# A causal attention and feed-forward block: row maxima in blocks of 4 heads by 32 queries, and 32x32 turns on VectorE

### What does this kernel compute?

```
x: (16, 512, 256) float32, H = 16 heads, KVH = 4 key/value heads, DH = 16
xn   = layernorm(x)
q, k, v = xn @ Wq.T, xn @ Wk.T, xn @ Wv.T        # q: 16 heads, k and v: 4 heads, each used by 4 query heads
s    = q @ k.T * DH**-0.5 + causal(-inf above the diagonal)
o    = softmax(s) @ v                             # per head
x    = x + layernorm(o @ Wo.T)
f    = layernorm(x) @ weight.T + pooled(layernorm(x)) @ disha    # pooled: sum over 4 groups of 64 features
out  = x + layernorm(f)
```

### What was edited?

Units 2 to 7 take their maxima in blocks: ScalarE first copies a unit's stacked queries into `QP`, where 128 columns are 4 heads by 32 queries, and a matmul of query block j runs over 128 qt + 32 (j+1) keys in place of 128 (qt+1) (units 0 and 1 stay by head). The number of maxima steps stays at 16 for a unit. The turned maxima, the turned result and the result turned back are now made by VectorE in 32x32 blocks (`nc.vector.transpose`), the result straight from PSUM; TensorE's turns and ScalarE's copies of all three are gone. The rows of Wo are permuted on the host to match. The turned maxima are written by four DMAs for a unit. GpSimd's share of the first layer norm adds a negated mean in place of subtracting, and the constants are made in another order. All order tables and the bank string are new.

```diff
+BLOCKED = [2, 3, 4, 5, 6, 7]
...
+    def keys_of(u, j):
+        b, qt = UNIT_AT[u]
+        return P * qt + QB * (j + 1) if u in BLOCKED else P * (qt + 1)
...
-                sp.dma_start(QS[MAX_ROW:P:MAX_STEP, b, :, P * qt:P * (qt + 1)].bitcast(F32),
-                             mT_sb[:, u, :]).then_inc(m_stacked[u], 16)
+                for k in range(HG):
+                    t0 = P * qt + QB * k
+                    if u in BLOCKED:
+                        sp.dma_start(QS[MAX_ROW:P:MAX_STEP, b, TG * k:TG * (k + 1), P * qt:P * (qt + 1)].bitcast(F32),
+                                     mT_sb[2 * H * k:2 * H * k + 4 * TG, u, :]).then_inc(m_stacked[u], 16)
+                    else:
+                        sp.dma_start(QS[MAX_ROW:P:MAX_STEP, b, :, t0:t0 + QB].bitcast(F32),
+                                     mT_sb[2 * H * k:2 * H * (k + 1), u, 0:QB]).then_inc(m_stacked[u], 16)
...
+                for k, j in part:
+                    w = keys_of(u, j)
+                    if u in BLOCKED:
+                        queries = QP[row:row + TILE, u % 2, k, j, :]
+                    else:
+                        queries = QS[row:row + TILE, b, k, P * qt:P * (qt + 1)]
+                    last = nc.tensor.matmul(bank("max", n)[:, at_column:at_column + w], queries,
+                                            KS[row:row + TILE, b, k % TG, 0:w], start=True, stop=True,
+                                            skip_group_check=True)
...
-                nc.tensor.transpose(bank("turn_m", u)[:, 0:P], msplit[:, u % 2, :], identf[:]).then_inc(mT_in_psum, 1)
...
-                for h in range(HG):
-                    last = nc.tensor.transpose(bank("turn_o", u)[:, P * h:P * (h + 1)],
-                                               oT_raw[:, u % KEEP, P * h:P * (h + 1)], identf[:])
-                last.then_inc(o_turned, 1)
...
-                for c in range(NC):
-                    last = nc.tensor.transpose(bank("turn_o_normed", u)[:, P * c:P * (c + 1)],
-                                               o_sb[:, u % KEEP, P * c:P * (c + 1)], identf[:])
-                last.then_inc(oT_in_psum, 1)
...
+            def block_q(u):
+                b, qt = UNIT_AT[u]
+                act.wait_ge(q_stacked[PART_OF[u]], 16 * len(Q_PART))
...
+                for i in range(TG):
+                    last = nc.scalar.copy(QP[:, u % 2, i].rearrange("p j (h t) -> p h j t", h=HG),
+                                          QS[:, b, i:TH:TG, P * qt:P * (qt + 1)].bitcast(F32).rearrange(
+                                              "p h (j t) -> p h j t", j=HG))
+                last.then_inc(q_blocked, 1)
...
+            def turn_m(u):
+                n = P if u in BLOCKED else QB
+                dve.wait_ge(m_split, u + 1)
+                nc.vector.transpose(mT_sb[:, u, 0:n], msplit[:, u % 2, 0:n]).then_inc(mT_ready, 1)
+
+            def turn_o(u):
+                dve.wait_ge(pv_done, FIRST[u + 1] // KVH)
+                if u >= KEEP:
+                    dve.wait_ge(o_normed, u - KEEP + 1)
+                nc.vector.transpose(o_turned_sb[:, u % KEEP, :], bank("pv", u)[:]).then_inc(o_turned, 1)
...
+            def turn_back(u):
+                dve.wait_ge(o_normed, u + 1)
+                if u >= KEEP:
+                    dve.wait_ge(y_in_psum, u - KEEP + 1)
+                nc.vector.transpose(oT[:, u % KEEP].rearrange("p c (j t) -> p c j t", j=HG),
+                                    o_sb[:, u % KEEP, :].rearrange("p (j c x) -> p j c x", j=HG, c=NC)).then_inc(oT_ready, 1)
```

More of the change, by code:

```diff
@@ L30 @@
[L30 to L36, removed]
@@ L37 @@
-    "ffn": dict(enumerate([1900, 3100, 7300, 7906, 7906, 7907, 7908, 7908], 0)),
+    "max_tile": dict(enumerate([-996, -996, -996, -995, -995, -995, -995, -995, -995, -993, -993, -992, -992, -992, -992, -992,
[5 rows of a table added]
+    "pv": dict(enumerate([600, 1102, 1300, 2000, 2200, 2500, 3500, 3700, 3900, 4300, 4800, 5100, 5400, 6000, 7000, 7000, 7000,
+        7900, 7900, 7901], 0)),
+    "transpose_x": dict(enumerate([-1000, -999, -997, -994], 0)),
+    "project_kv": dict(enumerate([-1000, -998, -992, 900], 0)),
@@ L38 @@
+    "project_q": dict(enumerate([-1000, -999, -995, -993], 0)),
+    "turn_v": dict(enumerate([200, 300, 1101, 2900], 0)),
+    "wf_means": dict(enumerate([-996], 0)),
+    "out_project": dict(enumerate([1100, 2300, 4600, 6600, 7900, 7902, 7902, 7904], 0)),
+    "turn_x2": dict(enumerate([1300, 6600, 7501, 7901, 7903, 7904, 7905, 7906], 0)),
+    "ffn": dict(enumerate([1600, 7500, 7900, 7902, 7904, 7905, 7906, 7906], 0)),
 }
 ACT_AT = {
-    "copy_mT": dict(enumerate([-995, 100, 1000, 2200, 3301, 5000, 6100, 6600], 0)),
@@ L49 @@
[L49 to L54, removed]
+    "block_q": dict(enumerate([-994, -993, 1101, 2200, 3700, 4600], 0)),
@@ new lines @@
+    "copy_xT": dict(enumerate([-1000, -998, -996, -995], 0)),
+    "high_k": dict(enumerate([-1000, -996, 500, 1000], 0)),
+    "high_q": dict(enumerate([-999, -997, -994, -992], 0)),
+    "keep_v": dict(enumerate([-1000, -997, 301, 900], 0)),
+    "keep_q": dict(enumerate([-998, -995, -993], 1)),
+    "take_v": dict(enumerate([100, 300, 1200, 2900], 0)),
+    "ln2_squares": dict(enumerate([1000, 2300, 5100, 6800, 7901, 7904, 7904], 0)),
+    "ln2_scale": dict(enumerate([1100, 2500, 5400], 0)),
@@ L55 @@
+    "ln3_squares": dict(enumerate([1200, 4800, 7000, 7901, 7904, 7906, 7908, 7909], 0)),
+    "copy_x2T": dict(enumerate([1200, 6800, 7800, 7903, 7905, 7905, 7907], 0)),
+    "ln4_squares": dict(enumerate([1600, 7900, 7902, 7904, 7906, 7908, 7909], 0)),
+    "scale_f": dict(enumerate([2100, 7901], 0)),
 }
 DVE_AT = {
-    "ln1_stats": dict(enumerate([-1000, -999, -999, -998], 0)),
-    "ln1_var": dict(enumerate([-1000, -999, -999, -996], 0)),
-    "ln1_apply": dict(enumerate([-1000, -997], 0)),
@@ L70 @@
-    "copy_x2T": dict(enumerate([8705], 7)),
-    "ln4_var": dict(enumerate([8706], 7)),
-    "finish_last": dict(enumerate([8703, 8704, 8705, 8705, 8706, 8706], 2)),
+    "ln1_stats": dict(enumerate([-1000, -998, -997, -995], 0)),
+    "ln1_var": dict(enumerate([-1000, -998, -996, -994], 0)),
+    "ln1_apply": dict(enumerate([-999, -997], 0)),
+    "low_k": dict(enumerate([-996], 0)),
+    "low_q": dict(enumerate([-994], 0)),
+    "sum_wf": dict(enumerate([-995], 0)),
+    "wo_rows": dict(enumerate([-994], 0)),
@@ new lines @@
+    "wf_rows": dict(enumerate([-994], 0)),
+    "wf_columns": dict(enumerate([600], 0)),
+    "block_causal": dict(enumerate([-1000], 0)),
+    "turn_m": dict(enumerate([700, 1300, 2801, 4401, 5901, 7701, 8400, 8700], 0)),
+    "turn_o": dict(enumerate([2600, 3800, 5900, 7000, 8500, 8700, 8704, 8705], 0)),
+    "invert_z": dict(enumerate([2700, 4200, 6300, 7700, 8501, 8701, 8704, 8705], 0)),
+    "norm_o": dict(enumerate([2800, 4400, 6700, 8100, 8700, 8703, 8704, 8705], 0)),
+    "turn_back": dict(enumerate([2801, 4500, 6800, 8500, 8702, 8704, 8704, 8706], 0)),
@@ L73 @@
+    "ln2_var": dict(enumerate([8708], 7)),
+    "ln2_apply": dict(enumerate([8701, 8705, 8707, 8707, 8709], 3)),
+    "copy_x2T": dict(enumerate([8709], 7)),
+    "ln4_var": dict(enumerate([8710], 7)),
+    "finish_last": dict(enumerate([8706, 8708, 8709, 8709, 8710, 8710], 2)),
 }
 POOL_AT = {
[L75 to L78, removed]
@@ L87 @@
-    "finish_out": dict(enumerate([1500, 2500], 0)),
+    "ln1_rstd": dict(enumerate([-998, -996, -994, -991], 0)),
+    "neg_mean": dict(enumerate([-996, -995, -995, -992], 0)),
+    "ln1_apply": dict(enumerate([-993, -988], 2)),
+    "low_k": dict(enumerate([-990, 700, 701], 1)),
+    "low_q": dict(enumerate([-991, -987, -986], 1)),
+    "mask_causal": dict(enumerate([-999], 0)),
+    "ones_v": dict(enumerate([-997], 0)),
+    "ones_k": dict(enumerate([-1000, -989], 0)),
+    "zero_q": dict(enumerate([-998, -996, -994, -990], 0)),
@@ L88 @@
+    "split_max": dict(enumerate([-988, -987, 500, 1100, 1500, 1901, 1902, 2301], 0)),
+    "ln2_rstd": dict(enumerate([700, 1101, 1901, 2301, 3101, 3103, 3103, 3105], 0)),
+    "ln2_apply": dict(enumerate([700, 1300, 2300], 0)),
+    "slack4": dict(enumerate([800, 2300, 2500, 3103, 3104, 3106, 3107, 3107], 0)),
+    "ln4_rstd": dict(enumerate([1100, 3100, 3102, 3103, 3105, 3106, 3107, 3107], 0)),
+    "finish_out": dict(enumerate([1900, 3101], 0)),
 }
 SP_AT = {
-    "stack_high_k": dict(enumerate([0, 4, 5, 8], 0)),
@@ L91 @@
[L91 to L94, removed]
+    "stack_high_k": dict(enumerate([0, 3, 6, 7], 0)),
+    "stack_low_k": dict(enumerate([0, 2, 7, 7], 0)),
+    "stack_high_q": dict(enumerate([0, 1, 5, 6], 0)),
+    "stack_low_q": dict(enumerate([0, 3, 4, 5], 0)),
+    "stack2_high_q": dict(enumerate([0], 0)),
     "stack2_low_q": dict(enumerate([0], 0)),
-    "stack_m": dict(enumerate([4, 5, 9, 10, 10, 10, 10, 10], 0)),
@@ L105 @@
+    "5602164257061452670142573016450713645071364507123654107256142756142756134275163402765314025361402573"
+    "61257036457120437"
 )
 KEEP_AT = {'transpose_x': {0: 12}}
+BLOCKED = [2, 3, 4, 5, 6, 7]
```

(151 more changed lines are left out.)

118 lines of the change are left out of this document (31 added, 87 removed), and 10 rows, old and new, of the table PE_AT.

### What does the profiler show before the change?

The page is one execution under the profiler, slowest core; times in us unless marked ns, Lnnn a source line. Parts: engine busy times, 40 slices in busy tenths (PEclk is TensorE's granted clock), DMA queues, the critical chain, the costliest instruction groups (busy, mean ns, idle before and its releaser), DMA issues.

```text
span 103.3 us, 2221 instructions; the slowest of 8 cores (103.0 to 103.3 us)
## 1 busy us (share of the span) xinstructions
PE 94.5 (91%) x595; PEld 55.7 (54%) x595; DVE 77.9 (75%) x328; ACT 77.1 (75%) x186; POOL 63.2 (61%) x133
## 2 busy tenths in 40 slices
PE   4989698997999999999999899999999999999910
PEld 1338477973745735663457433644453646688800
DVE  3367999999799999999998668987982220458571
ACT  3952435262958859999899899999998999688810
POOL 7765989992678379435883217510741849268870
PEclk9999999999999999999999999999999999999995
DMA  2978466343154800200000000000000110000232
GB/s 52 296 188 253 113 190 217 100 128 79 25 202 125 294 6 3 102 6 6 0 0 0 4 9 0 3 0 6 0 10 6 57 51 0 0 0 13 69 127 102
DMA packets 8219, 7.34 MB, mean 71 GB/s; under 512 B 784, under 2 KB 7952, under 8 KB 8208
## 3 DMA queue, kind: packets, MB, share of 16 engines
q1 hardware_dynamic: 7920, 6.95, 22.2%
q10 hardware_dynamic: 288, 0.26, 0.8%
HBM read 2.10 MB, written 1.05 MB: 30 GB/s over the span
## 4 chain that ended last, share of the span: by engine, by line
PE 61%; DMA 10%; ACT 8%; SPq 6%; issue 5%; POOL 3%; DVE 2%; POOLq 1%; ACTq 0%
PE ps_bank L632 16%; PE ps_bank L616 11%; PE ps_bank L598 9%; DMA dish_sb<-dish 6%; PE ps_bank L659 6%; PE ps_bank L677 4%; ACT PT L772 4%; ACT ln_squares L791 4%; PE ps_bank L641 4%; SPq L359 3%; DMA QS<-q_split 2%; DMA KS<-k_split 2%; PE ps_bank L649 2%; POOL ln_rstd L1033 2%; PE ps_bank L551 2%
## 5 line engine op out<-in xcount | busy, mean ns | idle before, releaser
L902 DVE CUSTOM_DVE_ANT_0 masked_scores<-ps_bank,causal 128x128 bf16<-128x128 f32 (+3 forms) x128 | 54.0, 486 | 4.3 <-PE ps_bank L598 4.2
L772 ACT ACTIVATE PT<-ps_bank 128x512 f32<-128x512 f32 x80 | 42.2, 606 | 2.2 <-PE ps_bank L616 1.7
L1102 POOL TENSOR_SCALAR_AFFINE_SELECT PT<-PT 128x512 f32<-128x512 f32 x32 | 19.6, 634 | 12.7 <-ACT PT L772 12.6
L598 PE MATMUL ps_bank<-KS,QS 64*128 64x128 f32 (+3 forms) x128 | 22.3, 353 | 1.0 <-DMA KS<-k_split 0.7
L616 PE MATMUL ps_bank<-QS,KS 64*128 64x512 f32 x80 | 20.8, 434 | 0.0
L632 PE MATMUL ps_bank<-PT,V 128*32 128x512 f32 x160 | 20.3, 601 | 0.1
L598 PEld LDWEIGHTS ps_bank<-KS,QS 64*128 64x128 f32 x128 | 13.3, 185 | 8.9 <-DVE m_raw L902 3.3
L616 PEld LDWEIGHTS ps_bank<-QS,KS 64*128 64x128 f32 x80 | 10.5, 184 | 6.0 <-DVE m_raw L902 1.9
L1033 POOL TENSOR_TENSOR ln_rstd<-ln_veps,powexp 128x1 f32<-128x1 f32 (+1 forms) x20 | 11.8, 590 | 1.7 <-POOL ln_veps L1039 0.2
L902 DVE DVE_READ_ACCUMULATOR2_ANT m_raw<- 128x1 f32 x128 | 10.6, 82 | 0.0
L911 DVE RECIPROCAL rz<-ps_bank 128x16 f32<-128x16 f32 x8 | 2.0, 255 | 9.5 <-PE ps_bank L641 9.5
(11 more groups left out here) (84 smaller groups left out, 129.1 us busy)
## 6 DMA issues: line engine op xcount, KB each, us to landing
QS<-q_split SPq DMA_DIRECT2D x9, 256.0 KB, 2.6
block_out<-xhat SPq DMA_DIRECT2D x8, 128.0 KB, 1.9
x_sb<-x SPq DMA_DIRECT2D x7, 128.0 KB, 5.0
KS<-k_split SPq DMA_DIRECT2D x12, 64.0 KB, 2.1
QS<-q_split SPq DMA_DIRECT2D x6, 128.0 KB, 2.2
wout_sb<-wout SPq DMA_DIRECT2D x1, 512.0 KB, 5.9
wqkv_sb<-wqkv SPq DMA_DIRECT2D x1, 256.0 KB, 3.3
x_sb<-x ACTq DMA_DIRECT2D x1, 128.0 KB, 2.9
```

Source lines behind the costliest of these rows:

```text
L598: last = nc.tensor.matmul(bank("max", n)[:, w * i:w * (i + 1)], QS[row:row + TILE, b, s, P * qt:P * (qt + 1)], KS[row:row + TILE, b, s % T ...
L772: nc.scalar.activation(PT[:, s % RING, :], bank("s", s)[:], ACT.Exp).then_inc(exp_done, 1)
L902: nc.vector.tensor_tensor_reduce(out=masked_scores[:, done % 3, 0:w], in0=bank("max", n)[:, w * i:w * (i + 1)], in1=causal[:, S - w:S], sc ...
L1102: nc.gpsimd.affine_select(out=v, in_=v, compare_op=ALU.is_ge, fill=0.0, base=0, pattern=[[0, HG], [1, P]], channel_multiplier=-1).then_inc ...
```

### How fast was the old version?

| | before |
|---|---|
| device time, 3 runs | 104.92 us median (104.83 to 105.07) |
| span of the profiled execution, first to last instruction, slowest core | 103.3 us (the eight cores: 103.0 to 103.3) |
| TensorE matmul (PE) busy | 94.5 us, 91% |
| VectorE (DVE) busy | 77.9 us, 75% |
| ScalarE (ACT) busy | 77.1 us, 75% |
| GpSimd (POOL) busy | 63.2 us, 61% |
| 80 exponentials on ACT | 42.2 us, 606 ns each |
| 128 mask-and-maximum steps on DVE, and reading each result | 54.0 us and 10.6 us |
| 128 matmuls for the maxima on PE | 22.3 us |
| ACT copies: 8 of a unit's result, 7 of it turned back, 8 of turned maxima | 4.7, 2.6 and 2.0 us |
| chain that ended last | PE 61%, DMA 10%, ACT 8% of the span |

### Faster or slower?

Change in run time: +1.6%.

The changed kernel took 106.61 us (median of 6 runs, 106.09 to 107.42) against 105.03 us before (6 runs, 104.83 to 105.24): a ratio of 1.0161, 95% interval 1.0124 to 1.0199, so about 1.6% slower. 100.2 us was forecast. The metric is the slowest core. Ratios leave out runs in which one die (cores 0 to 3 or 4 to 7) as a whole ended over 1% later than the other at a lower clock, or that took over 1.5% more than the same kernel's fastest run. Two of these six are left by that; the medians over all runs are 1.5% apart.

What follows compares the result with a forecast made beforehand. TensorE was taken as busy almost throughout from 30 us, with VectorE (30 to 40 us) then ScalarE (from 50 us) nearly full beside it. 104.9 - 3.5 - 1.2 gave about 100.2 us, range 97.0 to 103.8.

Steps and rivals of the forecast that it cites:

- TensorE sheds 12.8 us: Whole kernel: TensorE loses turns of 5.0, 3.0 and about 2.3 us, plus 2.5 of 22.3 us of maxima matmuls.
- VectorE gets about 5 us heavier: Whole kernel: VectorE saves 4.8 us on maxima columns, gains 10.5 us of turns, and stands at about 83 us.
- ScalarE gets 2.2 us lighter: Whole kernel: ScalarE loses copies of 4.7, 2.6 and 2.0 us and gains twelve block copies, 7.1 us.
- Nothing, or a loss of 1 us, before 45 us: Up to 45 us: VectorE is full, so no gain is expected, perhaps a loss of 1 us.
- 3 to 4 us from the exponentials on: From 45 us: ScalarE and TensorE set the pace, and ScalarE's mostly late lightening gives 3 to 4 us.
- 1 to 1.5 us in the tail: Tail: result to projection passes one engine in place of three, two turns and a copy fewer, gaining 1 to 1.5 us.
- The strongest way to the other side: Around maxima and first exponentials: full VectorE, costlier turns, four DMAs and block copies delay; ends near 106.5 us; slower 0.12.

### Why was the prediction wrong?

**The main cause.** The changed kernel leaves TensorE thinner work between 22 and 32 us (7.90 to 8.48 us busy on its eight cores against 9.32 to 10.00 before), and on some cores (six of eight in one profiled run of it, four of eight in another) its granted clock then falls to half, 0.50, for 3 to 10 us. Such a core ends up to 4.1 us later than one that keeps its clock (104.3 against 100.2 us in one execution, and all eight cores of the kernel before end at 103.0 to 103.3 us), and the slowest of eight sets the time. With 13 dummy matmuls in the waits of that stretch, and one wait that keeps GpSimd from running under a VectorE step, all cores kept their clock and ended at 101.2 to 102.2 us in the profiled run, and in four of six runs the kernel was faster than before, by a ratio of 0.9885 (0.9862 to 0.9909). With that GpSimd wait and no dummies one core still fell to 0.50 and ended at 104.7 us, and ten runs lay between 104.05 and 110.22 us, median 106.38 us. The Trainium skill says, on the page "TensorE: Matmul & The Clock Gate", section "Part 1: The HAM clock gate", "the default state is throttled, and activity releases the throttle"; the traces agree in part: the fall on the slowest core came in a microsecond with 0.08 us of matmuls, but its clock then stayed at 0.50 for nine microseconds in which TensorE was busy all the time, and a core with a gap of 0.93 us at the same place kept its clock.

**Step by step.**

- *TensorE sheds 12.8 us.* Wrong: it shed 4.3 us on a core with full clock (94.5 to 90.2). The turns went as counted, 10.3 us, but the maxima's matmuls rose from 22.3 to 23.6 us in place of falling by 2.5: with 32 columns one takes 236 ns on that core and with 128 columns 288 ns, so shorter key ranges save little, and of the saving 9.0 us is left. The other 4.7 us is spread over matmuls whose number did not change (the 80 score tiles 20.8 to 21.5 us, the 160 with V 20.3 to 20.7 us, and smaller groups); what made them longer is open.
- *VectorE gets about 5 us heavier.* Right: 77.9 to 83.2 us, though the terms given for it, 10.5 less 4.8 us, make 5.7. The three turns cost 11.2 us where 10.5 was estimated, the maxima lost 4.5 us, and the division, now reading from SBUF in strides, went from 425 to 583 ns.
- *ScalarE gets 2.2 us lighter.* Right: 77.1 to 75.2 us; the twelve block copies took 7.0 us.
- *Nothing, or a loss of 1 us, before 45 us.* This is the step that failed, doubly. The first exponential started at 27.6 us in place of 25.7 even on the core that ended first, a loss of 1.9 us (27.5 to 28.7 us on the eight cores, 25.4 to 25.7 before). And, which decided the outcome, it was taken for granted that a lighter TensorE works at the same clock: the warning had been in view, since TensorE's busy share is what was to be cut, yet neither the sum nor a rival had the clock in it. This term, put at nothing, was worth up to 4.1 us of the slowest core's span.
- *3 to 4 us from the exponentials on, 1 to 1.5 us in the tail.* Right on a core that kept its clock: from the first to the last exponential 60.0 us became 56.1, and from the start of the last exponential to the end 17.6 us became 16.5. The reason given for the tail was not quite so: from a unit's result to its projection two copies are gone, and both turns are still made, by VectorE. With the 1.9 us lost ahead that is -1.9 + 3.9 + 1.1 = 3.1 us, just the difference between 103.3 and 100.2 us of span. Between 40 and 80 us ScalarE is busy 39.3 of 40 us there, and TensorE 39.8; which of the two sets the pace was not tested.
- *The strongest way to the other side: VectorE too full, and four DMAs and block copies holding up the first exponentials, 106.5 us.* The time is almost met, by luck: part of the mechanism is seen (the late first exponential, and waits of 0.7 us for a block copy and 0.9 us for the four DMAs, that help to thin the stretch), but VectorE is not what made the kernel slower. With all of it in place and the clock held, the kernel is 1.15% faster in four of six runs.

**Four DMAs for one.** Their price depends on the order. Put into the kernel before, they alone cost 6.45% (111.93 against 105.16 us), and on one core TensorE's matmuls waited six times for them, 5.3 us in all; in the changed kernel they wait once, 0.9 us. That the new order makes the difference is argued from these waits and was not tested for units 2 to 7. With units 0 and 1 returned to one DMA each in the changed kernel four cores still lost clock behind 31 us (0.55 to 0.83 on average from 30 to 40 us), and it stayed slower than before (median 107.93 us, ratio from two of five runs 1.0139).

**What stays open.** Which single edit thins the stretch was not isolated: the new order, the turns that left TensorE, and two new waits of 0.7 and 0.9 us all lie in it. Nor was it shown what decides on which cores the clock falls: a core with 8.24 us busy kept it and one with 8.48 us lost it, and all eight cores wait 0.7 to 0.9 us for the maxima of unit 1 at the same place. With dummies and GpSimd wait two of six runs took 113.1 us, with four cores at 0.83 to 0.90, and with the wait alone two of ten took 110.2 us; the 26 runs of the kernel before all stayed below 106.0 us and the 11 of the changed kernel below 107.5 us, and the cause is not known. The stall of VectorE (a pair of steps of 3.83 us in place of 0.62, beside a row of GpSimd steps) showed on 3 of 24 cores in the profiles of variants of the changed kernel, and on none of 16 of the changed kernel itself. With the GpSimd wait against it alone the median was 106.38 us, with nothing changed 106.14 us, so no part of the stall in the loss is seen.

### What carries over to other kernels?

Taking work off TensorE can slow it down: before crediting a saving, ask how full TensorE stays in its thinnest stretch, look at the granted clock of every core and not only the slowest, and put dummy matmuls into the waits that open (here they and one wait turned 1.6% slower into 1.15% faster in four of six runs, at a price: cores that kept their clock ended at 101.2 to 102.2 us with the dummies, and at 99.3 to 101.2 us with the wait alone). When the metric is the slowest of eight cores, a mishap that strikes any one core is paid in full. Price a new DMA issue by who waits for it in the present order, not by its length.

### What did the runs show of the hardware that was not expected?

- On the slowest core TensorE's clock fell within the microsecond in which it had almost nothing to do (0.08 us), and then stayed at 0.50 for 9 us although TensorE was again fully busy (9.00 of 9.00 us). On another core of the same execution it fell in a fully busy microsecond behind two thin ones (0.66 and 0.43 us of matmuls), and was back after some 3.4 us (readings of 0.83, 0.50 and 0.82 in three stretches of 2 us).
- A pair of VectorE steps that takes 0.62 us took 3.83 us while GpSimd ran four steps without a pause, and ended within 0.2 us of the fourth. On a core where GpSimd's row began 0.97 us later, behind the pair, the pair took 0.62 us.
- Four issues on SyncE's queue, 0.52 to 0.66 us each, in place of one for each of eight units cost the old order 6.8 us of device time.
